# Attention: split parts of q and k gathered by halves of the sequence, a semaphore for each half

### What does this kernel compute?

```python
q, k, v = x @ wq, x @ wk, x @ wv          # (b, s, 32, 16)
q, k = rotary(q), rotary(k)
scores = einsum('bqhd,bkhd->bhqk', q, k) / 4      # float32
probs = softmax(where(causal, scores, min))
out = einsum('bhqk,bkhd->bqhd', probs, v).reshape(b, s, d) @ wo
```

### What was edited?

Each gather brings one half of the tokens and has its own semaphore, by buffer and half. It waits only for the halves of its own token range, and a gather now follows each of the four sends, the last one after the walk as before. TensorE waits for the first half at its first maximum and for the second half at the first maximum with a row block of the second half (`FIRST_LATE`, unit 11). There are 192 gathers of 128 KB in place of 96 of 256 KB.

```diff
+FIRST_LATE = min(n for n, unit in enumerate(MAX_UNITS) if unit[0] >= TB)
...
-        kept, rep, w_in = (a.kept0, a.kept1), (a.rep0, a.rep1), (a.w0, a.w1)
+        kept, rep, w_in = (a.kept0, a.kept1), ((a.rep00, a.rep01), (a.rep10, a.rep11)), (a.w0, a.w1)
...
                     def bring(u):
-                        w = units[u][0]
-                        for q in kept:
-                            sp.wait_ge(q, Gn * 32 + 16 * (u // 2 + 1))
+                        w, tb = units[u]
+                        half = slice(tb * BLK, tb * BLK + BLK)
+                        sp.wait_ge(kept[tb], Gn * 32 + 16 * (u // 2 + 1))
                         if from_on(Gn, 2):
                             sp.wait_ge(a.scores, Gn * (2 * NSC) - 2 * NSC)
                         for row, part in enumerate((Q_PARTS, K_PARTS)[w]):
-                            sp.dma_start((q6, k6)[w][row * HD:row * HD + HD, par * GH:par * GH + GH, :],
-                                         scratch[w, part].rearrange("h r t -> r h t")).then_inc(rep[par], 16)
+                            sp.dma_start((q6, k6)[w][row * HD:row * HD + HD, par * GH:par * GH + GH, half],
+                                         scratch[w, part, :, :, half].rearrange("h r t -> r h t")).then_inc(rep[par][tb], 16)
...
                         if from_on(Gn, 1):
-                            sp.wait_ge(rep[1 - par], copied(Gn - 1, 1 - par))
+                            sp.wait_ge(rep[1 - par][tb], copied(Gn - 1, 1 - par))
...
-                        if tb == 1 and (last_too or u < NU - 1):
+                        if last_too or u < NU - 1:
                             bring(u)
...
-                        if n == 0 and x == 0:
-                            pe.wait_ge(rep[r], copied(G, r))
+                        if x == 0 and (n == 0 or n == FIRST_LATE):
+                            pe.wait_ge(rep[r][i // TB], copied(G, r))
```

More of the change, by code:

```diff
@@ L183, in attention_stage @@
         n = semaphores(nc, ctx, "an", "x0 x1 x2 x3 stats aggr lnv rstd xn tr ev")
-        a = semaphores(nc, ctx, "aa", "w0 w1 proj took swap sin rot hi rest mid lo kept0 kept1 rep0 rep1 vproj vt vtr vdone "
+        a = semaphores(nc, ctx, "aa", "w0 w1 proj took swap sin rot hi rest mid lo kept0 kept1 rep00 rep01 rep10 rep11 vproj vt vtr vdone "
                        "act_rd scores max max_rd m_ready m_in m_chain m_split va pv out")
```

### What does the profiler show before the change?

One profiled execution on the slowest core, in us unless ns is written; L12 is line 12 of the kernel. 1 busy time (PEld: TensorE's weight loads), 2 busy tenths in 40 slices (PEclk: granted clock), 3 DMA queues, 4 the chain that ended last, 5 costly groups with the idle time before them and its releaser, 6 DMA issues. The chain is left out here.

```text
span 2361.2 us, 29384 instructions
## 1 busy us (share of the span) xinstructions
PE 1951.7 (83%) x7500; PEld 823.3 (35%) x7500; DVE 1693.3 (72%) x2531; ACT 1170.0 (50%) x2435; POOL 986.5 (42%) x775
## 2 busy tenths in 40 slices
PE   5489898898988938957888889888888877767997
PEld 3234343343433314533333323333333322223553
DVE  5467575565665605766499989998999989983554
ACT  3055564545645542225677666665776654431111
POOL 1000000000000001112199989998999889981121
PEclk9699999999999978978899999999999988998999
DMA  4451442514415043202320031001300130004120
GB/s 148 67 86 35 71 84 41 86 35 72 86 25 86 7 112 101 64 32 72 150 79 27 27 125 64 27 27 67 131 27 27 41 125 9 9 13 179 72 76 27
DMA packets 75335, 155.67 MB, mean 66 GB/s; under 512 B 13167, under 2 KB 26223, under 8 KB 70464
## 3 DMA queue, kind: packets, MB, share of 16 engines
q1 hardware_dynamic: 75199, 154.07, 25.0%
HBM read 119.47 MB, written 34.08 MB: 65 GB/s over the span
## 5 line engine op out<-in xcount | busy, mean ns | idle before, releaser
L1382 POOL TENSOR_TENSOR hc<-hs,work 128x512 f32<-128x512 f32 x512 | 671.1, 1330 | 87.4 <-DVE hs L1482 79.3
L1160 PE MATMUL ps<-hc,identity 128*128 128x512 f32 x1024 | 553.9, 650 | 108.9 <-POOL hc L1382 99.5
L519 ACT ACTIVATE probs<-ps 128x512 f32<-128x512 f32 (+1 forms) x608 | 316.6, 577 | 320.0 <-PE ps L429 168.5
L1325 ACT ACTIVATE ps<-dts,na 128x512 f32<-128x512 f32 x512 | 346.9, 684 | 207.7 <-DVE hs L1482 205.9
L1160 PEld LDWEIGHTS ps<-hc,identity 128*128 128x128 f32 x1024 | 186.4, 200 | 458.3 <-POOL hc L1382 314.6
L1482 DVE TENSOR_TENSOR_SCAN hs<-ps,state,dbx 128x512 f32<-128x512 f32 x256 | 316.5, 1267 | 15.2 <-ACT ps L1325 11.4
L635 POOL TENSOR_TENSOR t_sin<-q_swap,cos_sin 128x512 f32<-128x512 f32 x32 | 41.6, 1301 | 682.8 <-DVE q_swap L556 682.8
L1482 DVE TENSOR_TENSOR_SCAN hs<-ps,dbx 128x512 f32<-128x512 f32 x256 | 304.3, 1208 | 14.9 <-ACT ps L1325 6.5
L393 PE MATMUL ps<-k,q 96*128 96x512 bf16 (+3 forms) x768 | 237.5, 349 | 81.9 <-DMA q<-split_parts 73.1
L593 DVE TENSOR_REDUCE mx<-ps 128x1 f32<-128x512 f32 (+3 forms) x432 | 271.1, 665 | 32.9 <-PE ps L393 17.3
L593 DVE TENSOR_REDUCE nm<-ps 128x1 f32<-128x384 f32 (+3 forms) x176 | 107.2, 640 | 241.2 <-PE ps L396 240.0
(11 more groups left out here) (178 smaller groups left out, 2415.5 us busy)
## 6 DMA issues: line engine op xcount, KB each, us to landing
work<-bc_d SPq DMA_DIRECT2D x32, 1024.0 KB, 10.9
split_parts<-parts SPq DMA_DIRECT2D x32, 384.0 KB, 4.8
k<-split_parts SPq DMA_DIRECT2D x48, 256.0 KB, 8.7
q<-split_parts SPq DMA_DIRECT2D x48, 256.0 KB, 8.6
wxr<-in_w_in SPq DMA_DIRECT2D x32, 256.0 KB, 2.7
wzr<-in_w_in SPq DMA_DIRECT2D x32, 256.0 KB, 2.6
y_d<-yo SPq DMA_DIRECT2D x32, 256.0 KB, 2.1
t_y<-y_d SPq DMA_DIRECT2D x4, 2048.0 KB, 10.5
```

The lines of the kernel that those rows point to most:

```text
L519: act.activation(probs[:, j % 2, h:h + heads, hi - w:hi], st_ps[u % SLOTS][:, 0:heads * w].rearrange("p (x n) -> p x n", x=heads), ACT.Exp ...
L1160: pe.matmul(ps[:, PY, :], keep.ident[:], hc[:, n % HC_RING, :], start=False, stop=(n == NS - 1)).then_inc(s.ys, 1)
L1325: act.activation(ps[:, PDA + DA_SLOT[n], :], dts[:, par, :], ACT.Exp, scale=col(na, m, n)).then_inc(s.da, 1)
L1382: pool.tensor_tensor(hc[:, n % HC_RING, :], hs[:, n % RING, :], bcb[:, NS + n, :], ALU.mult).then_inc(s.hc, 1)
```

### How long did it take before?

| | |
|---|---|
| time, median of 3 runs | 2366.74 us (2362.43 to 2368.13) |
| profiled execution | 2363.01 us, span 2361.2 us |
| PE busy | 1951.7 us, 83% of the span |
| DVE busy | 1693.3 us, 72% |
| ACT busy | 1170.0 us, 50% |
| POOL busy | 986.5 us, 42% |
| mean granted TensorE clock | 0.924 of full speed |
| gathers of k and of q | 48 each, 256 KB each, 8.7 and 8.6 us from issue to landing |

### Faster or slower?

Change in run time: -3.3%.

The kernel after took 2285.86 us (median of 4 runs, 2284.53 to 2289.54) beside 2365.66 us for the kernel before: ratio 0.9666, 95% interval [0.9649, 0.9683], 79.8 us less. The profiled execution took 2285.66 us, its span is 2283.9 us (before 2361.2 us), its mean granted TensorE clock 0.940 (before 0.924).

What follows compares the result with a forecast made beforehand. TensorE, working through its list in order and nearly continuously busy behind the waits, was taken to set the attention stage's end. Savings of 52 + 14 + 10 = 76 us gave 2291 us, range 2272 to 2314 us.

Steps and rivals of the forecast that it cites:

- The seven waits in the loop: Attention stage, before the seven later head groups: TensorE's waits for the last gather of q go, 52 us.
- The clock behind the wait: Matmuls after each of seven waits: without idle before them, part of their slow time goes, 1 to 2 us each, 10 us.
- Before the first group: Before the first head group: halved last gather lands some 6 us earlier, about eight microseconds of maxima done by then, 14 us.
- The added issues: SyncE's queue: twice as many transfers, taken as fitting into its idle time, with nothing subtracted in the sum.
- The way to the other side: Gathers: shorter rows as slow as whole, SyncE behind, wait only moves; 2370 us; chance within 0.3% 0.05, slower 0.02.

### Why was the prediction right?

The main cause of the 79.8 us is that TensorE, whose list sets the pace of the attention stage, no longer stands still between two groups of heads for the last gather of q: its waits for these gathers fell from 73.1 to 10.4 us, and what was left of the gain is mostly faster matmuls where the waits had been. The forecast was 76 us.

**The seven waits in the loop, forecast 52 us: held.** The forecast was that the first eleven maxima could start without the last gather and that the twelfth, the first to read the second half, would find it landed. Of 52.1 us of wait nothing is left in the loop, and because TensorE was otherwise busy almost without a gap, it came off the end. The chain of reasons was nevertheless more than was needed. With the split wait taken out, so that the first maximum waited for both halves, the kernel still took only 2297.3 us (beside it the kernel before took 2360.5 us): the last gather, half as large, lands about when TensorE arrives. With the split wait kept and the halves gathered only at the two points where the kernel before gathers, it took 2289.7 us: then the first half lands about in time, and the second before the twelfth maximum. Only with both taken out did most of the wait return, and the time went to 2347.2 us; what is left of the change there, and worth 13.3 us, is the half gathers themselves, whose data was back sooner (TensorE stood still for 41.7 instead of 52.1 us in the loop). The wait was about 7 us long, and either half of the change is worth nearly that much; so the loop's gain cannot be divided between them. The seven stretches of the loop that held the wait took 348.3 us before, 279.2 us with both, 280.9 us with the split wait alone and 285.8 us with the smaller last gather alone.

**The clock behind the wait, forecast 10 us: right, and too small.** The forecast was that matmuls slowed by the idle stretch in front of them would get back 1 to 2 us in each of seven groups. In the kernel before the 512-column matmul behind each of the seven waits took 0.63 us instead of 0.38 us; in the first group the granted clock behind the wait was 0.73, a mix of the levels 1.2 and 2.4 GHz. The loop gained 66.6 us, 14.5 us more than its waits. That this is the clock and not the transfer was shown by filling the wait of the kernel before with matmuls that nobody reads: the first maxima came hardly earlier (3.8 us in seven groups), the matmuls behind ran at 0.38 us and the granted clock was 1.00, and the kernel was 16.2 us faster, some 12 us of it beyond the earlier maxima. The Trainium skill, page "TensorE: Matmul & The Clock Gate", section "Part 1: The HAM clock gate", has the clock at 1.2 GHz after idling and at 2.4 GHz under work; the traces agree, with 0.63 us behind an idle stretch of 7 us and 0.38 us where there is none.

**Before the first group, forecast 14 us: mis-sized, 8.9 us.** The forecast added two savings: the last gather, still issued at about 69 us but halved, would land some 6 us earlier, and about 8 us of the maxima would be done by then. Both were too large. The last gather went out at 73.24 us, and the twelfth maximum, which waited 3.57 us for it, started at 81.03 us; in the kernel before the whole gather let the first maximum start at 83.38 us. So the data was there 2.4 us earlier and not 6. The eleven maxima in front of the twelfth took 5.9 us in the kernel before (83.38 to 89.32 us), so that 8 us of them could not be done. The issue came late because the halves are sent and gathered in turn on one queue: the fourth half is sent at 67.68 us, behind the wait for the third half to be stored in DRAM and behind its gather. Gathering the halves early did not bring the last of them sooner here: with one common wait the first maximum started at 79.5 us, whether the halves were gathered one by one or at the points of the kernel before. The split wait does help: with it the first score, with which the first group begins, came at 102.5 us instead of the 107.5 us of one common wait, 5 us by itself.

**The added issues, forecast as free: held in the loop.** The stretch in which the additional gathers are issued took 45.77 us beside 45.76 us in the first group of the loop, and 330.2 beside 329.0 us over seven. The way to the other side, that shorter rows make each gather as slow as a whole one and the wait only moves, did not come about: a half gather's median from issue to landing was 4.4 us, a whole one's 8.6 us.

That the total came so close owes something to luck: the two errors, 4.5 us too little for the clock and 5 us too much before the first group, nearly cancelled.

### What carries over to other kernels?

TensorE, working in order and waiting for a transfer, paid twice here: the wait, and the slow matmuls behind it; 52 us of wait cost 67 us. When the first consumers need only part of the data, compare how late the data is with how long those consumers take: here a wait of 7 us was hidden by eleven units of maxima that take, with the work between them, some 8 us, or by halving what the last transfer brings, and in the loop doing both gained little more than either (69.1 us against 67.4 and 62.4 us). At the start of a pipeline, where each piece waits on one queue for the piece before it, cutting transfers finer gains less than their size suggests: here the last half was issued 4.1 us later than the whole had been and was there only 2.4 us sooner.

### What did the runs show of the hardware that was not expected?

The same 1.5 MB of q, from the same point, were back sooner as twelve gathers of 128 KB with rows of 1 KB than as six of 256 KB with rows of 2 KB. With one wait for all of it, in the first group of the loop, the first maximum started 12.9 us behind the first issue (153.31 to 166.20 us) instead of 15.1 us (157.25 to 172.32 us), although issuing took 7.7 instead of 3.7 us; over seven groups TensorE's idle time was 41.7 instead of 52.1 us. While the data moved, the DMA engines carried 168 GB/s (157 to 164 us) instead of 125 GB/s (160 to 169 us). Why was not tried, and the number of transfers and the length of their rows changed together, so the runs do not tell which of the two it is. The Trainium skill, page "DMA: Bandwidth & Descriptors", section "Rules for kernel authors", advises to join many small transfers into one large one; in this run the larger ones, of 256 KB beside 128 KB, were not the faster.
